# Experts over token rows sorted by expert, instead of all experts over all rows

## The edit

Each token row, with its number and its four weights beside it, is written to the lists of the two experts it uses, in DRAM (`sorted_dram`), by indirect transfers on GpSimd. Of each expert's list the first block of 512 rows is always worked; 15 more blocks are placed at run time by the counts, 19 blocks in all; lists are filled beforehand with pad rows, whose results go to spare rows behind the output. The experts load a block's rows, transpose and split them, load and split the weights for each step anew, and add the weighted, gained results to the output by indirect accumulating transfers. The output is filled with x1 plus the gained second residual in the output projection. The low half of the hidden block moves from GpSimd to VectorE.

```diff
 # attention (second one: prepare=True), on the sync engine, at the end of each chunk
+                            if b == len(key_blocks[n]) - 1 and prepare:
+                                sp.wait_ge(scores_ready, PAIRS * (u + 1))
+                                for region in range(n, REGIONS, len(chunks)):
+                                    sp.dma_start(sorted_dram[region * BLOCK:(region + 1) * BLOCK, :], pads).then_inc(padded, 16)
...
 # out_projection (second one: rest_gain = gain_b)
+                    if rest_gain is not None:
+                        for c in range(NCH + 1):
+                            if c < NCH:
+                                if c >= 2:
+                                    sp.wait_ge(placed, 16 * (c - 1))
+                                sp.dma_start(x1[:, c % 2, :, :], by_tile(x1_dram)[:, tiles(c), :]).then_inc(x1_in, 16)
+                                sp.wait_ge(x1_in, 16 * (c + 1))
+                            if c >= 1:
+                                sp.wait_ge(based, c)
+                                sp.dma_start(by_tile(out[0:T, :])[:, tiles(c - 1), :], x1[:, (c - 1) % 2, :, :]).then_inc(placed, 16)
...
+                        nc.gpsimd.tensor_tensor(gain_out[:, :, :], X[:, tiles(c), :], row_bcast(rest_gain, TPC), ALU.mult).then_inc(gained, 1)
...
+                        nc.gpsimd.tensor_tensor(x1[:, c % 2, :, :], x1[:, c % 2, :, :], gain_out[:, :, :], ALU.add).then_inc(based, 1)
...
 # dispatch (in place of router): 48 scatters here, 16 at the start of experts
+                    def scatter(c, slot):
+                        for j in range(TPC):
+                            i = c * TPC + j
+                            nc.gpsimd.indirect_dma_start(sorted_dram, bass.IndirectOffsetOnAxis(idx[:, slot, i:i + 1], 0),
+                                                         rows[:, i, 0:RW], None).then_inc(scattered, 16)
...
 # experts, sync engine
+                    def load_rows(b):
+                        if b == 1:
+                            sp.wait_ge(late, 16 * TPC * (NCH - EARLY))
+                            sp.wait_ge(rows_in, 16)
+                        if b >= 2:
+                            sp.wait_ge(weighed, TPC * (b - 1))
+                            sp.wait_ge(summed, 16 * TPC * (b - 1))
+                        if b < E:
+                            src = sorted_dram[b * T:b * T + BLOCK, :]
+                        else:
+                            sp.wait_ge(plan_ready, 2)
+                            first = sp.value_load(row_at[0:1, b - E:b - E + 1], min_val=0, max_val=(REGIONS - 1) * BLOCK)
+                            src = sorted_dram[bass.ds(first, BLOCK), :]
+                        sp.dma_start(block_in[:, b % 2, :, :], src.rearrange("(j p) w -> p j w", p=P)).then_inc(rows_in, 16)
...
+                    for n in range(LAST):
+                        if n % HB == 1 and n // HB + 1 < NB:
+                            load_rows(n // HB + 1)
+                        m = n + LEAD + RAWS
+                        if HELD + RAWS <= m < LAST:
+                            first = load_piece(m, first)
...
 # experts, GpSimd
-                            nc.gpsimd.tensor_tensor(hl[:, u % 2, :], h[:, u % 2, :], hh[:, u % 2, :].bitcast(F32), ALU.subtract).then_inc(lo_done, 1)
+                    for b in range(NB):
+                        if b:
+                            pool.wait_ge(summed, 16 * TPC * b)
+                        for j in range(TPC):
+                            pool.wait_ge(weighed, TPC * b + j + 1)
+                            nc.gpsimd.indirect_dma_start(out, bass.IndirectOffsetOnAxis(block_in[:, b % 2, j, ID_AT:ID_AT + 1].bitcast(U32), 0),
+                                                         back[:, j, :], None, compute_op=ALU.add).then_inc(summed, 16)
...
 # experts, VectorE
+                    def weigh(b):
+                        dve.wait_ge(down_done, (b + 1) * HB)
+                        if b:
+                            dve.wait_ge(summed, 16 * TPC * b)
...
+                            nc.vector.scalar_tensor_tensor(out=back[:, j, :], in0=ps_y[:, j, :], scalar=w, in1=gain,
+                                                           op0=ALU.mult, op1=ALU.mult).then_inc(weighed, 1)
...
+                    for b in range(NB):
                         for u in range(HB):
+                            nc.vector.tensor_tensor(h[:, n % 2, :], h[:, n % 2, :], ps_3[n % 2][:, :], ALU.mult).then_inc(multiplied, 1)
+                            if u == 0 and b:
+                                weigh(b - 1)
...
+                            dve.wait_ge(hi_done, n + 1)
+                            nc.vector.tensor_tensor(hl[:, n % 2, :], h[:, n % 2, :], hh[:, n % 2, :].bitcast(F32), ALU.subtract).then_inc(lo_done, 1)
+                            m = split_at(n)
+                            if m is not None:
+                                dve.wait_ge(w_hi, m - HELD + 1)
+                                nc.vector.tensor_tensor(Wl[:, held(m)], raw[:, m % RAWS, :], Wh[:, held(m)].bitcast(F32), ALU.subtract).then_inc(w_lo, 1)
...
 # experts, TensorE (NB = 19 blocks, HB = 6 steps)
+                    for b in range(NB):
+                        pe.wait_ge(y_lo, b + 1)
                         for u in range(HB):
+                            up(b, u)
                             if u:
+                                down(b, u - 1)
+                            elif b:
+                                down(b - 1, HB - 1)
+                            if u == HB // 2 - 1 and b + 1 < NB:
+                                turn(b + 1)
+                    down(NB - 1, HB - 1)
```

More of the change, by code:

```diff
@@ L28 @@
 CHUNK = 512
+BLOCK = CHUNK
+RW = 264
+ID_AT = 256
+COMB_AT = 260
+FAR = 65536.0
 LN_EPS = 1e-5
@@ L61, in adaln_program @@
     k_dram = nc.dram_tensor("k_dram", (PARTS, D, T), F32, kind="Internal").ap()
+    TOP_K = 2
+    NB = TOP_K * T // BLOCK + E - 1
+    NDYN = NB - E
+    MAXK = T // BLOCK
+    REGIONS = E * MAXK + MAXK
+    sorted_dram = nc.dram_tensor("sorted_dram", (REGIONS * BLOCK, RW), F32, kind="Internal").ap()
+    AT_LOWER, AT_RUN0 = 0, E * E
+    AT_THR = AT_RUN0 + E
+    AT_BLOCK = AT_THR + E * (MAXK - 1)
+    AT_BROW = AT_BLOCK + NDYN
+    AT_EXPERT = AT_BROW + NDYN
     def wait_apart(eng, sem, value):
@@ L966, in _, with dispatch @@
                     by_pairs(pe, period, NCH - 2)
-    def router(name, X, rms_gain, Yh, Yl, Wh, Wl, comb, lower_dram, neg_half):
+    def dispatch(name, rows, rms_gain, Wh, Wl, table, counts, idx, mask_q, neg_half):
+        X = rows[:, :, 0:D]
+        EARLY = NCH // 2
+        OPS = 18
         with Space(name) as s:
             Wg = s.sb("Wg", [P, KD, E])
[L975 to L979, removed]
-            yT = s.sb("yT", [P, 2, KD, CHUNK])
[L981 to L988, removed]
-            squared, ms_done, rrms_done, normed = s.sem("squared"), s.sem("ms_done"), s.sem("rrms_done"), s.sem("normed")
-            turned, yT_ready, hi_done, lo_done = s.sem("turned"), s.sem("yT_ready"), s.sem("hi_done"), s.sem("lo_done")
-            logits, exped, step = s.sem("logits"), s.sem("exped"), s.sem("step")
@@ new lines, in dispatch @@
+            ids = s.sb("ids", [P, NT], I32)
+            tri, ones = s.sb("tri", [P, P]), s.sb("ones", [P, P])
+            raw = s.sb("raw", [P, 2 * WC])
+            sq = s.sb("sq", [P, D])
+            ssq, ms, rrms = (s.sb(n, [P, NT]) for n in ("ssq", "ms", "rrms"))
+            yT = s.sb("yT", [P, 2, KD, CHUNK])
+            top, total, rtotal, psum_, rsum = (s.sb(n, [P, TPC]) for n in ("top", "total", "rtotal", "psum_", "rsum"))
+            shifted, probs, ex, pm, rank, sel, out_of, behind, before = (
+                s.sb(n, [P, TPC, E]) for n in ("shifted", "probs", "ex", "pm", "rank", "sel", "out_of", "behind", "before"))
@@ new lines, in dispatch @@
+            above, equal = (s.sb(n, [P, TPC, E, E]) for n in ("above", "equal"))
+            place = s.sb("place", [P, TOP_K, TPC])
+            run, added_up = s.sb("run", [P, 2, E]), s.sb("added_up", [P, E])
+            ps_t = [s.ps(f"ps_t{n}", [P, KD, CHUNK]) for n in range(2)]
+            ps_g = [s.ps(f"ps_g{n}", [P, TPC, E]) for n in range(2)]
+            ps_pos = s.ps("ps_pos", [P, TPC, E])
+            ps_n = s.ps("ps_n", [P, E])
+            w_in, raw_in, ids_placed, ones_set, tri_done = s.sem("w_in"), s.sem("raw_in"), s.sem("ids_placed"), s.sem("ones_set"), s.sem("tri_done")
@@ L1002, in _, with rms @@
+                    for e in range(2):
+                        sp.dma_start(raw[:, e * WC:(e + 1) * WC], w_all[e]).then_inc(raw_in, 16)
+                        sp.wait_ge(raw_in, 16 * (e + 1))
+                    sp.wait_ge(scattered, 16 * TPC * (NCH + EARLY))
                 @block.gpsimd
                 def _(pool):
[L1004 to L1010, removed]
+                    def rms(c):
+                        pool.wait_ge(squared, (c + 1) * TPC)
```

(206 more changed lines are left out.)

408 lines of the change are left out of this document (234 added, 174 removed).

## The computation

```
def _moe(x, gate, w1, w2, w3):
    xf = x.reshape(-1, D)
    probs = jax.nn.softmax(xf @ gate, axis=-1)
    w, idx = jax.lax.top_k(probs, TOP_K)            # TOP_K = 2 of 4
    w = w / jnp.sum(w, axis=-1, keepdims=True)
    comb = jnp.einsum('nk,nke->ne', w, one_hot(idx, N_EXPERTS))
    out = jnp.zeros_like(xf)
    for e in range(N_EXPERTS):
        h = jax.nn.silu(xf @ w1[e]) * (xf @ w3[e])
        out = out + comb[:, e:e + 1] * (h @ w2[e])
    return out
...
x = x + _attention(_rmsnorm(x, g1), wq, wk, wv, wo)
x = x + _moe(_rmsnorm(x, g2), gate, w1, w2, w3)     # this is _L0_ffn_ref
...
x = x + gb * _L0_ffn_ref(h, ...)
```

## Baseline

| | before |
|---|---|
| time, median of 3 | 4420.52 us |
| profiled execution, its own time | 4422.09 us |
| profiled execution, span | 4420.3 us |
| TensorE matmul busy | 4226.0 us (96%) |
| VectorE busy | 3279.3 us (74%) |
| ScalarE busy | 2635.1 us (60%) |
| GpSimd busy | 470.8 us (11%) |
| mean DMA traffic | 39 GB/s |
| mean granted TensorE clock | 0.951 of full |

### One profiled run, no edit

The page is one execution under the profiler, slowest core; times in us unless marked ns, Lnnn a source line. Parts: engine busy times, 40 slices in busy tenths (PEclk is TensorE's granted clock), DMA queues, the critical chain, the costliest instruction groups (busy, mean ns, idle before and its releaser), DMA issues. The chain is left out here.

```text
span 4420.3 us, 89199 instructions
## 1 busy us (share of the span) xinstructions
PE 4226.0 (96%) x34414; PEld 2216.0 (50%) x34414; DVE 3279.3 (74%) x6854; ACT 2635.1 (60%) x3058; POOL 470.8 (11%) x352
## 2 busy tenths in 40 slices
PE   6799999999999999589999999999999979999999
PEld 4643333333333334454333333333333578888887
DVE  6799999999999981679999999999997042222233
ACT  2227777777777776223777777777777533333322
POOL 4500000000000000440000000000000013333332
PEclk8859999999999999776999999999999979999999
DMA  4541121122111001540011100100000110000001
GB/s 152 139 71 25 36 47 21 30 51 40 35 30 24 16 15 36 181 116 15 22 24 29 23 20 22 31 20 20 19 16 13 45 27 13 11 11 14 15 29 43
DMA packets 113936, 170.87 MB, mean 39 GB/s; under 512 B 17713, under 2 KB 53425, under 8 KB 113586
## 3 DMA queue, kind: packets, MB, share of 16 engines
q1 hardware_dynamic: 113586, 166.02, 15.6%
HBM read 125.06 MB, written 39.85 MB: 37 GB/s over the span
## 5 line engine op out<-in xcount | busy, mean ns | idle before, releaser
L719 ACT ACTIVATE att_prob<-att_sT 128x1024 f32<-128x1024 f32 (+3 forms) x2304 | 2198.1, 954 | 840.6 <-PE att_sT L819 421.7
L745 DVE TENSOR_REDUCE att_part_max<-att_s_max 128x1 f32<-128x512 f32 x3584 | 2200.5, 686 | 54.9 <-PE att_s_max L804 44.4
L804 PE MATMUL att_s_max<-att_K,att_Q 48*128 48x512 f32 (+3 forms) x4608 | 1712.1, 452 | 45.8 <-DMA att_K<-k_dram 29.9
L819 PE MATMUL att_sT<-att_Q,att_K 50*128 50x512 f32 (+3 forms) x4608 | 1647.0, 432 | 0.0
L840 PE MATMUL att_o_acc<-att_prob,tok_b 128*17 128x256 f32 (+1 forms) x17408 | 1341.0, 380 | 1.1 <-ACT att_prob L719 1.1
L804 PEld LDWEIGHTS att_s_max<-att_K,att_Q 48*128 48x128 f32 x4608 | 735.5, 192 | 936.8 <-DVE att_part_max L745 608.7
L819 PEld LDWEIGHTS att_sT<-att_Q,att_K 50*128 50x128 f32 x4608 | 694.3, 186 | 122.3 <-issue 105.8
L840 PEld LDWEIGHTS att_o_acc<-att_prob,tok_b 128*17 128x17 f32 x17408 | 289.1, 95 | 684.5 <-issue 334.9
L1225 DVE TENSOR_TENSOR moe_h<-moe_gated,moe_ps 128x512 f32<-128x512 f32 x192 | 132.2, 689 | 571.8 <-ACT moe_gated L1188 570.9
L742 DVE CUSTOM_DVE_ANT_0 att_masked_s<-att_s_max,mask_q 128x128 f32<-128x128 f32 (+3 forms) x1024 | 448.3, 487 | 89.2 <-PE att_s_max L804 70.5
L1188 ACT ACTIVATE moe_gated<-moe_ps 128x512 f32<-128x512 f32 x192 | 115.0, 599 | 396.1 <-PE moe_ps L1256 396.1
(11 more groups left out here) (134 smaller groups left out, 2824.5 us busy)
## 6 DMA issues: line engine op xcount, KB each, us to landing
att_Q<-q_dram SPq DMA_DIRECT2D x384, 128.0 KB, 3.9
att_K<-k_dram SPq DMA_DIRECT2D x192, 128.0 KB, 4.2
q_dram<-qkv_parts SPq DMA_DIRECT2D x32, 512.0 KB, 3.2
k_dram<-qkv_parts SPq DMA_DIRECT2D x16, 512.0 KB, 2.8
moe_raw<-w_all SPq DMA_DIRECT2D x24, 288.0 KB, 2.8
att_K<-k_dram SPq DMA_DIRECT2D x192, 32.0 KB, 1.8
qkv_xb<-x SPq DMA_DIRECT2D x8, 512.0 KB, 4.0
qkv_cos<-rope SPq DMA_DIRECT2D x8, 512.0 KB, 4.5
```

The source lines that it names most:

```text
L719: nc.scalar.activation(prob[:, u % 2, 2 * p:2 * p + 2, off:CHUNK], sT[p][:, :, off:CHUNK], ACT.Exp, scale=DH ** -0.5).then_inc(exp_done, 1)
L745: nc.vector.reduce_max(part_max[:, n % 2, h, j, b:b + 1], bank[i % BANKS][:, 0:w], AX.X).then_inc(item_taken, 1)
L804: nc.tensor.matmul(out[:, 0:w], Q[MAX_ROWS, n % QSLOTS, h, j * P:(j + 1) * P], K[MAX_ROWS, slot, kh(h), 0:w], start=True, stop=True).then_ ...
L819: mm = nc.tensor.matmul(sT[p][:, h % 2, off:CHUNK], K[SCORE_ROWS, slot, kh(h), at:at + P], Q[SCORE_ROWS, n % QSLOTS, h, off:CHUNK], start= ...
```

## A guess before measuring

TensorE was taken to set the pace in the experts: 325 us removed, less 38, 85, 35, 45 and 20 given back, is 102 us, from 4420.5 to about 4320 us, range 4215 to 4420 us.

## Timing with the edit

Change in run time: +0.4%.

The changed kernel takes 4437.46 us (median of 7 runs, 4433.64 to 4442.82) against 4419.62 us before: a ratio of 1.004, 95% interval 1.0029 to 1.0052. It is slower by about 18 us, where 102 us less were forecast.

The account below looks back on a forecast made before the run.

Parts of the forecast that it names:

- What is removed: Expert stage, TensorE: 192 steps of 4.17 us (801 us) become 114 (476 us), so 325 us are removed.
- The stall in each block: Experts' loop: next rows land near 18 us, TensorE wants them at 12.5; 5 us in 17 blocks, 85 us.
- The 2 us forecast for the transposes: Experts: 8 more matmuls transpose each block, 0.43 us busy each, overlapping; about 2 us a block, 38 us in all.
- The dispatch: Dispatch, 60 us before: small chained VectorE steps per chunk and 48 scatters add 45 us.
- The output projection: Second output projection, some 40 us: two GpSimd additions a chunk and serial loads and stores add 35 us.
- The way to the other side: Accumulating scatters of 4 us or more: each block 12 us longer, dispatch by 100 us, near 4500 us; slower 0.15.
- not 182: Experts' net gain: 325 us removed, less 38 for transposes, 85 for stalls, 20 for late scatters and last additions.

## Review

### Why the prediction was wrong

The main cause of the outcome: the 325 us of matmuls were removed as forecast, and 343 us were given back: 202 in the experts, 90 in the dispatch and 51 in the projection, most of it in waits of one engine's queue for another's. The largest is in the experts' loop, where the next block's rows wait for a buffer that holds the row numbers of an earlier block's additions, and that the program frees only when these have landed (whether they need it so long was not tried). With a third buffer the kernel took 4316.82 us instead of 4437.46, and with the load issued a block ahead as well 4269.66 us: 168 us less.

- **What is removed: right.** 192 steps of one hidden block become 114 at about 4.2 us, 325 us less on TensorE. With the row wait gone, a block of six steps and its transposes takes 25.96 us, at full clock; the transposes are 1 us of it.
- **The stall in each block: right mechanism, mis-sized.** The prediction counted four additions 1.3 us apart, a landing and a load, and came to 5 us of stall in 17 blocks, 85 us. Measured are 7.4 us in 17 blocks, 125 us: the additions are 1.85 us apart, and reading the block's row number into a register costs 0.77 us ahead of 15 of the loads. With the clock behind it (next point) this term, at 85 us, was half of what its removal gave back, 168 us.
- **The clock behind the stall: left out.** After 7.8 us with hardly a matmul TensorE's granted clock was 0.50, the lower of its levels (1.2 GHz): the first 12 up matmuls behind a block's transposes took 4.4 and 3.5 us by turns, not 2.8, and 8 transposes 1.97 us where they take 1.1 us or less at full clock. That is some 1.2 us and 0.9 us a block, about 36 us in all. The run with the third buffer and the earlier load bears this out: TensorE's idle time ahead of the transposes fell by 125 us and the time by 168, so that 42 us are not idle time. The Trainium skill, in "TensorE: Matmul & The Clock Gate", Part 1, says that the half rate is the idle state and that activity lifts it; the trace agrees. The 2 us forecast for the transposes, from rows of the router at a clock of 0.55, were thus right by luck: the stall halved the clock.
- **The dispatch: the wrong step.** The prediction put 45 us on "small chained VectorE steps per chunk and 48 scatters", without a working; at its own 1.3 us the scatters alone are 62 us, so it took most of them to overlap with the rest. They took turns with VectorE's steps instead: 60.8 us became 151.0 us. Each chunk's scatters wait for VectorE's row numbers, and the reciprocal root (of the RMS norm) that VectorE needs for its next pass stood behind them in GpSimd's program, so a chunk took 10 us of scatters, then 10.7 us of waiting, 22 us in all. With squares and roots computed four chunks ahead, not two, the dispatch took 98.7 us and the kernel 4390.73 us, 47 us less.
- **The output projection: mis-sized, by the same fault.** 35 us were forecast, 51 came (41.9 to 93.3 us). GpSimd makes TensorE's copies and now also the additions; the first of these waits for x1, whose loads are issued behind all loads of the other base rows, and TensorE was idle 29 us in that one wait. With x1 loaded beside the base rows, and the third buffer and the earlier roots as well, the kernel took 4236.71 us; the other two, each measured alone, account for 167 of the 201 us saved. That leaves 33 us for this, by subtraction; the stage itself became 26 us shorter.
- **The way to the other side: not the one named.** The prediction named additions of 4 us or more. They cost GpSimd 1.65 us and follow 1.85 us apart. With plain writes in their place (the sum left out) the kernel took 4385.09 us: adding costs 52 us here, which alone would have left the change ahead, but most of the stall stays without it (72 of 125 us). The sum of that case was wrong too: 12 us in each of 17 blocks and a dispatch of 100 us for 45 come to 259 us on top of 4320, near 4580 us and not 4500.

In sum: the experts gave 123 us and not 182, the dispatch cost 90 and not 45, the projection 51 and not 35. These three misses are 120 us, the distance between 102 us faster and 18 us slower. The step that failed is thus the pricing of what is given back: the stall of each block too short and without the lower clock behind it, and scatters taken to overlap with VectorE's steps that took turns with them. What of the dispatch's remaining 98.7 us could hide behind other work was not tried.

### What to carry to other kernels

Price a chain by following it once around its loop: which buffer does the load fill, who reads that buffer last, and what stands ahead of the load and of each producer in its in-order queue. Durations that would overlap on separate engines add up as soon as one instruction that the next round needs is queued behind work that waits for this round. And a stall that recurs in every block can cost more than its length on TensorE (here 168 us for 125 of idle time): see what clock the matmuls after it are granted.

### What the runs showed of the hardware

- An indirect scatter of 128 rows holds GpSimd 0.96 to 0.99 us and follows the one before it by 1.26 us; with addition into DRAM of 1 KB rows it is 1.55 us (mean 1.65) and 1.85 us. From issue to landing the medians from 3900 to 4300 us were 3.0 us for a plain write of these rows and 4.2 us for the addition. The Trainium skill, in "DMA: Bandwidth & Descriptors", section "Anatomy of one DMA — SWDGE (gpsimd) path", calls the generation of descriptors "small, variable"; the trace has no row for that part alone, but GpSimd is held for all of the 1.55 us, four times in each block.
- The load of a block's rows, 528 KB, took 3.9 us (median) with no addition in flight, and 6.0 us (median, 3900 to 4200 us, with the third buffer alone) when it ran beside the additions. Weight pieces were in flight in both.
